# Loading edges and weights ahead of the zeroes, finding shifted keys without DRAM, one table fewer, and the last layer's normalisation on ScalarE

## What was changed

1. Edges and weights are loaded first; then the constants are made; the zeroes are stored by ScalarE's queue once the weights have landed. Combining the weights comes after the plan.
2. The order test and the plan no longer read shifted copies of the pairs from DRAM. Neighbours inside a partition are read from the same tile at an offset of one column, and those across partitions come through two one-column matmuls with shift matrices (`down`, `up`).
3. `slot_rows` is no table of its own but the first SLOTS rows of `sums_in`, and is not zeroed.
4. In the last layer VectorE computes `shift = -mean * rstd`, and ScalarE applies `rstd * x + shift` in four activations per block, in place of four VectorE instructions.

```diff
@@ -144,44 +149,47 @@
 
 
 @contextmanager
-def zero_tables(nc, first, late):
+def zero_tables(nc, s, tables):
 
 
     part = 49
     stored = nc.alloc_semaphore("zeros_stored")
-    late_stored = nc.alloc_semaphore("late_zeros_stored")
-    counts = {stored: 0, late_stored: 0}
+    count = 0
     with nc.sbuf_tensor("zeros", [P, part * W], F32) as zeros:
         with phase(nc, "zero", "cleared") as (block, q):
             @block.vector
             def _(dve):
                 nc.vector.memset(zeros[:, :], 0.0).then_inc(q.cleared, 1)
 
-            @block.sync
-            def _(sp):
-                sp.wait_ge(q.cleared, 1)
-                for sem, tables in ((stored, first), (late_stored, late)):
-                    for table in tables:
-                        rows = table.rearrange("(p r) w -> p (r w)", p=P)
-                        width = rows.shape[1]
-                        for c in range(0, width, part * W):
-                            n_cols = min(part * W, width - c)
-                            sp.dma_start(rows[:, c:c + n_cols], zeros[:, 0:n_cols]).then_inc(sem, 16)
-                            counts[sem] += 1
+            @block.scalar
+            def _(act):
+                nonlocal count
+                act.wait_ge(q.cleared, 1)
+                act.wait_ge(s.weights_loaded, 16 * s.weight_loads)
+                for table in tables:
+                    rows = table.rearrange("(p r) w -> p (r w)", p=P)
+                    width = rows.shape[1]
+                    for c in range(0, width, part * W):
+                        n_cols = min(part * W, width - c)
+                        act.dma_start(rows[:, c:c + n_cols], zeros[:, 0:n_cols]).then_inc(stored, 16)
+                        count = count + 1
 
         def first_done():
             with phase(nc, "zeroed") as (block, q):
-                @block.sync
-                def _(sp):
-                    sp.wait_ge(stored, 16 * counts[stored])
+                @block.scalar
+                def _(act):
+                    act.wait_ge(stored, 16 * count)
 
         yield first_done
-        with phase(nc, "late_zeroed") as (block, q):
-            @block.sync
-            def _(sp):
-                sp.wait_ge(late_stored, 16 * counts[late_stored])
-    nc.clear_and_free_semaphores([stored, late_stored])
+    nc.clear_and_free_semaphores([stored])
     nc.all_engine_barrier()
+
+
+def between_partitions(nc, pe, s, shifted, edge_cols):
+
+
+    nc.tensor.matmul(shifted[:, 0:1], s.down[:, :], edge_cols[:, 0:1], start=True, stop=True)
+    return nc.tensor.matmul(shifted[:, 1:2], s.up[:, :], edge_cols[:, 1:2], start=True, stop=True)
...
+        shifted = ctx.enter_context(nc.psum_tensor("order_shifted", [P, 512], F32))
         row = ctx.enter_context(nc.psum_tensor("order_row", [P, 512], F32))
-        with phase(nc, "order", "padded", "stored", "loaded", "step", "turned") as (block, q):
-            @block.sync
-            def _(sp):
-                sp.dma_start(sorted_pairs.rearrange("(p t) w -> p t w", t=T), s.pairs[:, :, :]).then_inc(q.stored, 16)
-                sp.wait_ge(q.stored, 16)
-                sp.wait_ge(q.padded, 1)
-                sp.dma_start(before[0:1, 1:T, :], sorted_pairs[0:T - 1, :].rearrange("(p t) w -> p t w", p=1)
-                             ).then_inc(q.loaded, 16)
-                sp.dma_start(before[1:P, :, :], sorted_pairs[T - 1:SLOTS - 1, :].rearrange("(p t) w -> p t w", t=T)
-                             ).then_inc(q.loaded, 16)
-
+        with phase(nc, "order", "step", "cols_ready", "shifted", "least_ready", "turned") as (block, q):
             @block.vector
             def _(dve):
                 v = nc.vector
-                v.memset(before[:, :, :], -1).then_inc(q.padded, 1)
-                dve.wait_ge(q.loaded, 32)
                 steps = Steps(dve, q.step)
                 steps.then(v.tensor_copy(key[:, :], s.pairs[:, :, 0]))
-                steps.then(v.tensor_copy(key_before[:, :], before[:, :, 0]))
-                steps.wait()
-                steps.then(v.tensor_tensor(key[:, :], key[:, :], key_before[:, :], ALU.subtract))
-                steps.wait()
-                steps.then(v.tensor_reduce(least[:, :], key[:, :], AX.X, ALU.min))
+                steps.wait()
+                steps.then(v.tensor_copy(edge_cols[:, 1:2], key[:, 0:1]))
+                v.tensor_copy(edge_cols[:, 0:1], key[:, T - 1:T]).then_inc(q.cols_ready, 1)
+                steps.then(v.tensor_tensor(rise[:, 1:T], key[:, 1:T], key[:, 0:T - 1], ALU.subtract))
+                dve.wait_ge(q.shifted, 1)
+                steps.then(v.tensor_tensor(rise[:, 0:1], key[:, 0:1], shifted[:, 0:1], ALU.subtract))
+                steps.wait()
+                v.tensor_reduce(least[:, :], rise[:, :], AX.X, ALU.min).then_inc(q.least_ready, 1)
                 dve.wait_ge(q.turned, 1)
...
-                sp.dma_start(s.pairs[:, :, :], flat.rearrange("(p t) w -> p t w", t=T)).then_inc(q.loaded, 16)
-                sp.wait_ge(q.padded, 2)
-                sp.dma_start(before[0:1, 1:T, :], flat[0:T - 1, :].rearrange("(p t) w -> p t w", p=1)
-                             ).then_inc(q.loaded, 16)
-                sp.dma_start(before[1:P, :, :], flat[T - 1:SLOTS - 1, :].rearrange("(p t) w -> p t w", t=T)
-                             ).then_inc(q.loaded, 16)
-                sp.dma_start(after[0:P - 1, :, :], flat[1:SLOTS - T + 1, :].rearrange("(p t) w -> p t w", t=T)
-                             ).then_inc(q.loaded, 16)
-                sp.dma_start(after[P - 1:P, 0:T - 1, :], flat[SLOTS - T + 1:SLOTS, :].rearrange(
-                    "(p t) w -> p t w", p=1)).then_inc(q.loaded, 16)
                 sp.wait_ge(q.linear, 4)
...
-                v.memset(before[:, :, :], -1).then_inc(q.padded, 1)
-                v.memset(after[:, :, :], -1).then_inc(q.padded, 1)
-                dve.wait_ge(q.loaded, 80)
                 steps = Steps(dve, q.step)
                 steps.then(v.tensor_copy(key[:, :], s.pairs[:, :, 0]))
-                steps.then(v.tensor_copy(key_before[:, :], before[:, :, 0]))
-                steps.then(v.tensor_copy(key_after[:, :], after[:, :, 0]))
+                steps.wait()
+                v.tensor_scalar(edge_cols[:, 0:1], key[:, T - 1:T], 1.0, None, ALU.add).then_inc(q.cols_ready, 1)
+                v.tensor_scalar(edge_cols[:, 1:2], key[:, 0:1], 1.0, None, ALU.add).then_inc(q.cols_ready, 1)
+                dve.wait_ge(q.shifted, 1)
+                steps.then(v.tensor_scalar(beside[:, :], shifted[:, 0:2], -1.0, None, ALU.add))
...
-                steps.then(v.tensor_tensor(same[:, :], key[:, :], key_before[:, :], ALU.is_equal))
-                steps.then(v.tensor_tensor(goes_on[:, :], key[:, :], key_after[:, :], ALU.is_equal))
+                steps.then(v.tensor_tensor(same[:, 1:T], key[:, 1:T], key[:, 0:T - 1], ALU.is_equal))
+                steps.then(v.tensor_tensor(same[:, 0:1], key[:, 0:1], beside[:, 0:1], ALU.is_equal))
+                steps.then(v.tensor_tensor(goes_on[:, 0:T - 1], key[:, 0:T - 1], key[:, 1:T], ALU.is_equal))
+                steps.then(v.tensor_tensor(goes_on[:, T - 1:T], key[:, T - 1:T], beside[:, 1:2], ALU.is_equal))
...
+        with phase(nc, "weight_loads", "x") as (block, q):
             @block.sync
             def _(sp):
                 with nc.allow_non_contiguous_dma(reason="a few biases by partitions"):
                     for sb, dram in loads:
-                        sp.dma_start(sb, dram).then_inc(q.loaded, 16)
-
+                        sp.dma_start(sb, dram).then_inc(loaded, 16)
+
+        s.weights_loaded, s.weight_loads = loaded, len(loads)
+
+        def combine():
+            combine_weights(nc, s, att_rows, scratch, gat_b, skip_b, gat_w_t, pair_sums)
+
+        yield combine
+    nc.clear_and_free_semaphores([loaded])
+    nc.all_engine_barrier()
...
+def spread_of(nc, q, dve, moments, rstd, shift, n, place):
+
+    v = nc.vector
+    dve.wait_ge(q.rstd_ready, n + 1)
+    v.reciprocal(rstd[:, place, :], rstd[:, place, :]).then_inc(q.inverted, 1)
+    dve.wait_ge(q.inverted, n + 1)
+    if begun(n - 2):
+        dve.wait_ge(q.normed, 4 * (n - 1))
+    v.scalar_tensor_tensor(shift[:, place, :], moments[:, place, :, 0], -1.0, rstd[:, place, :], ALU.mult, ALU.mult
+                           ).then_inc(q.shifted, 1)
+
+
+def centre(nc, q, act, rows, to, rstd, shift, n, place):
+
+    act.wait_ge(q.shifted, n + 1)
+    for c in range(4):
+        nc.scalar.activation(to[:, c, 0:D], rows[:, c, :], ACT.Identity, bias=shift[:, place, c:c + 1],
+                             scale=rstd[:, place, c:c + 1]).then_inc(q.normed, 1)
...
+                    if last and live(j - layer - 4):
+                        n, place = j - layer - 4, (slot + layer) % 2
+                        if begun(n - 2):
+                            act.wait_ge(rows_stored[place], 8 * (n - place))
```

(110 more changed lines are left out.)

10 lines of the change are left out of this document (4 added, 6 removed).

## The program it belongs to

```python
def propagate(x, fi, ti, W1, b1, W2, b2):
    h = relu(concat([x[fi], x[ti]]) @ W1 + b1)
    return segment_sum(h @ W2 + b2, ti)

agg = propagate(x, src, dst, *msg) + propagate(x, dst, src, *rev)
x1 = layernorm(x + x + relu(concat([agg, x]) @ upd_W1 + upd_b1) @ upd_W2 + upd_b2)

src, dst = concat([src, arange(n)]), concat([dst, arange(n)])
y = x1
for i in range(3):
    h = (y @ W[i]).reshape(n, 4, 128)
    e = leaky_relu((h * a_src[i]).sum(-1)[src] + (h * a_dst[i]).sum(-1)[dst], 0.2)
    alpha = segment_softmax(e, dst)
    z = segment_sum(alpha[:, :, None] * h[src], dst).mean(axis=1) + b[i]
    y = z + z @ skip_W[i] + skip_b[i]
    if i != 2: y = relu(y)
return layernorm(x1 + y)
```

## The kernel as it stood

| what | value |
|---|---|
| median of 3 runs | 7486.76 us (7473.26 to 7487.08) |
| profiled execution | 7485.84 us, span 7484.1 us |
| busy: PE, DVE, ACT, POOL | 70%, 57%, 27%, 62% |
| zero stores: first issue | 14.72 us; sums_out x9, sums_in x1, slot_rows x8 |
| messages: first gather issued | 276.12 us |
| last layer, 6200 to 6500 us (gathering): busy PE, DVE, ACT, POOL; DMA share | 237.90, 280.99, 142.63, 232.35 us; 0.91 |
| weights loaded in the opening | about 3.3 MB, by their shapes |
| last layer, 7000 to 7300 us (weighing): busy PE, DVE, ACT, POOL | 280.05, 289.76, 43.82, 170.95 us |
| layer 1 weighing, 5500 to 5900 us | 57 blocks |
| layer 2 weighing, 6900 to 7300 us | 58 blocks |

### Its profile

How to read it: one execution, slowest core, us unless ns; L and a number is a source line. 1 busy time by engine, 2 the same in 40 slices (tenths; PEclk the granted TensorE clock), 3 DMA queues, 4 the chain that set the end, 5 groups by cost and what they waited for, 6 DMA issues and landing times. The chain is left out here.

```text
span 7484.1 us, 107155 instructions
## 1 busy us (share of the span) xinstructions
PE 5228.1 (70%) x20515; PEld 2968.0 (40%) x20515; DVE 4244.8 (57%) x11933; ACT 2038.3 (27%) x4740; POOL 4607.0 (62%) x4338
## 2 busy tenths in 40 slices
PE   0265555555648888877765999677399977747997
PEld 0143343434435555544442444344144433323333
DVE  1244444444435555545556666344666659988998
ACT  0122222222223333323321222344122224421111
POOL 0377777777756666657752555777155567733555
PEclk9688888888879999988887999898699989978999
DMA  7444444444436666649972445677144559944554
GB/s 313 60 102 100 98 95 100 99 99 100 96 105 187 181 178 175 177 135 294 299 240 85 151 158 161 203 249 248 64 146 155 160 182 297 298 140 127 155 162 135
DMA packets 829284, 1217.86 MB, mean 163 GB/s; under 512 B 179424, under 2 KB 381126, under 8 KB 826847
## 3 DMA queue, kind: packets, MB, share of 16 engines
q1 hardware_dynamic: 520197, 734.30, 31.5%
q0 software_dynamic: 181984, 248.06, 15.8%
q10 hardware_dynamic: 127008, 234.48, 8.5%
HBM read 703.84 MB, written 560.34 MB: 169 GB/s over the span
## 5 line engine op out<-in xcount | busy, mean ns | idle before, releaser
L1718 POOL DMA_INDIRECT src_rows_g<-x_rows,gidx_g x1176 | 1230.6, 1046 | 389.2 <-issue 338.9
L2202 POOL DMA_INDIRECT x_rows<-rows_n,sidx_n x784 | 797.5, 1017 | 869.3 <-ACT node_scores L2277 527.6
L2233 PE MATMUL p_sum_n<-scaled_n,gat_f 128*128 128x512 f32 x2352 | 1085.8, 605 | 0.0
L757 POOL DMA_INDIRECT sums_out<-rev_rows,ridx x392 | 642.5, 1639 | 228.0 <-issue 149.7
L2316 DVE TENSOR_TENSOR scaled_n<-difference_n,p_wide_n 128x512 f32<-128x512 f32 x1176 | 726.8, 679 | 38.2 <-DMA difference_n<-differences 26.8
L2233 PEld LDWEIGHTS p_sum_n<-scaled_n,gat_f 128*128 128x128 f32 x2352 | 459.3, 195 | 586.9 <-issue 579.1
L2202 POOL DMA_INDIRECT out<-normal_n,sidx_n x392 | 385.4, 983 | 464.2 <-DVE normal_n L1173 367.8
L1408 POOL DMA_INDIRECT slot_rows<-new_rows,places x392 | 396.2, 1011 | 249.5 <-DVE places L1564 115.7
L2218 PE MATMUL p_wide_n<-pieces_n,sel 12*128 12x512 bf16 x1176 | 391.9, 386 | 220.4 <-DMA pieces_n<-pieces_table 133.2
L2267 ACT ACTIVATE new_t_n<-sums_t_n,bias_cols 128x512 f32<-128x512 f32 x294 | 212.1, 722 | 1222.7 <-DVE sums_t_n L2337 1222.7
L958 DVE TENSOR_TENSOR hidden<-hid,b_edge 128x256 f32<-128x256 f32 x392 | 166.5, 425 | 662.0 <-PE hid L850 662.0
(11 more groups left out here) (323 smaller groups left out, 10473.6 us busy)
## 6 DMA issues: line engine op xcount, KB each, us to landing
alone_in_g<-x_first_t SPq DMA_DIRECT2D x294, 256.0 KB
differences<-difference_g ACTq DMA_DIRECT2D x294, 256.0 KB
difference_n<-differences SPq DMA_DIRECT2D x294, 256.0 KB
ends_t_n<-nodes_t SPq DMA_DIRECT2D x294, 256.0 KB, 3.3
x_rows<-alone_rows_g ACTq DMA_DIRECT2D x196, 272.0 KB
hidden_before_t<-hid_cols SPq DMA_DIRECT2D x98, 512.0 KB, 3.7
hidden_before<-hidden_before_t SPq DMA_DIRECT2D x98, 512.0 KB, 3.9
nodes_t<-ends_next_n ACTq DMA_DIRECT2D x196, 256.0 KB
```

What stands on the lines that cost most here:

```text
L757: pool.indirect_dma_start(sums_out[:, :], bass.IndirectOffsetOnAxis(ap=ridx[:, half, k:k + 1], axis=0), rev_rows[:, half, k, :], None, com ...
L1718: pool.indirect_dma_start(rows[:, slot, c, :], None, x_rows[:, :], bass.IndirectOffsetOnAxis(ap=gidx[:, slot, c:c + 1], axis=0)).then_inc( ...
L2202: pool.indirect_dma_start(table[:, :], bass.IndirectOffsetOnAxis(ap=sidx[:, slot, c:c + 1], axis=0), normal[:, slot, c, :] if last else ro ...
L2233: mm = nc.tensor.matmul(p_sum[place][:, :], s.gat_f[:, layer, h * D:(h + 1) * D], scaled[:, place, h, :], start=False, stop=h == HEADS - 1)
```

## Forecast, written ahead of the run

Transfers were taken to bound the opening, GpSimd layer 2's gathering, and TensorE its weighing once VectorE was relieved. 7486.8 - 142 (opening) - 36 (weighing) = 7309 us, range 7265 to 7355 us.

## Timing with the edit

The edit saved 2.8% of the run time.

The kernel with the change takes 7274.7 us (median of 4 runs, 7269.24 to 7279.31) against 7481.07 us before in the same comparison; the ratio is 0.9724, 95% interval 0.9708 to 0.9741. The profiled execution has a span of 7276.7 us against 7484.1 us, 207.4 us less, at about the same mean granted clock (0.892 and 0.891).

The account below looks back on a forecast made before the run.

Parts of the forecast that it names:

- the largest term: Opening: first gather of the messages comes at about 134 us instead of 276.1 us, 142 us saved.
- the term of the weighing loop: Weighing of layer 2: 0.37 us less per block over 98 blocks, 36 us saved.
- The zeroes: Opening: at 0.40 MB/us the remaining half takes 68 us, done at about 127 us, after weights at about 58 us.
- The end of the opening: Order test, plan and combining the weights, some 45 us, fit under the zeroes; first gather at about 134 us.
- Gathering of layer 2: GpSimd is busy or issuing all the time, so four VectorE instructions less per block give nothing; ScalarE has room.
- Weighing of layer 2: VectorE leads at 6.90 us per block; after the change TensorE leads, at about 6.53 us per block.
- What VectorE gave up: Weighing of layer 2: VectorE gives up about 1.1 us per block, less 0.1 for the new bias.
- The strongest way to the other side: Both loops: ScalarE's chain 1.2 us per block longer, 235 us; opening gains only 80 us: 7640 us; given little chance.

## Review

### Why the prediction was right, and where it was wrong

The forecast was 7309 us, with a range of 7265 to 7355 us; 7274.7 us was measured. The direction and the largest term held; the term of the weighing loop was half of what was measured, and for a wrong reason. The misses were 35.2 us too little for the weighing loop, 4.3 us too little for the opening and 9.8 us for a drain that the forecast left out; the kernel before was also 5.7 us faster in this comparison than the 7486.8 us from which the forecast had started. That the time stayed inside the range is in part luck: without the 9.8 us of the drain it would have been 7264.9 us, at its very edge.

The main cause is the opening. The first gather of the messages came at 276.1 us before and comes at 129.8 us after, 146.3 of the 207.4 us by which the profiled span shrank. 142 us had been forecast. Its parts, each run alone or together in the kernel before: leaving out one zeroed table of 27.3 MB brought the first gather forward by 63.9 us and the whole to 7414.0 us; taking the neighbouring keys in SBUF, with no copies through DRAM, brought it forward by 54.4 us and the whole to 7428.8 us; both together by 116.7 us, to 7363.8 us. The remaining 29.6 us are, by difference, the new order of the loads, which was not run alone.

- The zeroes. The forecast took 0.40 MB/us for them, from the whole stretch with its weights, which made 68 us of one table. In the kernel before one table less brought 63.9 us, which is 0.43 MB/us. The Trainium skill, DMA: Bandwidth & Descriptors, section Specifications, gives 435 GB/s as the ceiling of the path to SBUF. The trace agrees: the stretches of 8 and 10 us in which the zeroes filled the transfer engines moved 406 to 434 GB/s, and none went above it. In the kernel after the zeroes ran from 52 us to about 121 us, 69 us, with the plan's stores among them and a thin end. So the 68 us came out about right there, by a rate that was too low and an end that had not been foreseen, and the zeroes began 6 us before the forecast 58 us.
- The end of the opening. The forecast had the order test, the plan and the combining of the weights fit under the zeroes, which alone would set the end at 127 us. They only just fitted. The last zeroes landed at about 121 us, and the combining ended at 121.9 us, because the plan's three stores landed only after 20.8 us among the zeroes (1.5 us in the kernel before, with no zeroes moving) and kept the next phase waiting. Both ends fell together, and the first gather came 4 us earlier than the forecast 134 us.
- Gathering of layer 2. That four VectorE instructions less per block give nothing held for the loop: 527.3 us before and after and 524.0 us with the normalisation back on VectorE, GpSimd busy or issuing all the time. The forecast left out the drain behind it. There no gather is left to hide the chain, and the last blocks go to and fro between VectorE's moments and bias and ScalarE's square root and four activations (1.65 us for the four, against 1.11 us on VectorE), every 4.25 us in place of 3.47 us. VectorE may not overwrite the totals of two blocks back before ScalarE has normalised them, and in the last blocks it waited 1.87 us each for that. Nine blocks in place of seven and a half were left when the last gather was issued. The stretch from the last gather to the first widening matmul grew from 152.1 to 161.9 us; with the normalisation back on VectorE it was 155.0 us.
- Weighing of layer 2. Here a step failed. The forecast said that TensorE leads the weighing of layer 1 at 7.02 us per block, so that TensorE, with 0.49 us less of turning matmuls, would stop layer 2 at 6.53 us, a gain of 36 us. Layer 2 runs at 6.13 us per block and gained 71.2 us; with the normalisation back on VectorE it took 664.8 us again. TensorE leads in neither. With one of four heads' matmuls left out in the kernel after, some 0.9 us of TensorE per block, the weighings of layers 0, 1 and 2 took 672.5, 670.6 and 591.6 us, against 674.9, 673.6 and 594.6 us. What holds layers 0 and 1 is a loop of waits: VectorE may not fill the next store indices before the store of two blocks back has landed (148.3 of 400 us of waiting in layer 1), and the scan, ScalarE's copies and the next store hang on that. With four index tiles in place of two this wait was gone, both layers fell from 674.9 and 673.6 us to 619 us, and the whole to 7190.2 us. The limit taken over from layer 1 was thus not one of TensorE, and layer 2 does not have it: there VectorE waited 2.0 of 400 us for a store. TensorE's own limit in layer 1 was seen in that run, 6.38 us per block; less the 0.49 us of turning matmuls that layer 2 does not have, it would be some 5.9 us there, an estimate, below the 6.13 us measured.
- What VectorE gave up. The forecast had 1.0 us per block, from the 1.1 us of the four instructions less 0.1 us for the bias. VectorE's busy time fell from 6.66 us (386.38 us by 58 blocks) to 5.82 us (378.20 by 65), so by 0.84 us; the bias took 0.16 us (10.6 us by 65). The period fell from 6.86 to 6.13 us, by 0.73 us, and what it holds beside the busy time rose from 0.20 to 0.31 us. It is still busy 94.6% of the stretch, and taking work from TensorE does not help, so VectorE most likely still leads; no run took more work from it.

What misled was TensorE's busy time, 385.87 of 400 us in layer 1 before. The Trainium skill, Perfetto Trace Analysis, section Identifying the Most-Contended Engine, states that the busy share of matmuls is no good measure of how close TensorE is to its roofline. The runs agree: with a quarter of the heads' matmuls left out, TensorE was still shown busy 376.92 of 400 us in layer 2, and the loop ran no faster. The sign that counted was VectorE's wait for a store, 150.9 us in the same stretch, where VectorE was busy 248.65 us: the two fill the 400 us.

The strongest way to the other side was ScalarE lengthening both loops by 1.2 us per block and stores starved by the zeroes, which would leave 80 us of the opening's gain. The first did not come: ScalarE was busy 166.48 of 400 us in the weighing and 220.99 of 300 us in the gathering, and cost only in the drain. The second came in small: stores did land late among the zeroes, 20.8 us, and yet the opening gained 146.3 us.

### What to carry to other kernels

A limit read off a sister loop holds only if it is known what leads there. Find the engine whose busy time and one wait fill the stretch, and follow that wait round, before an engine that merely looks busy is named; a run with less work on the suspect, and one with the wait taken away, settled it here. In an opening, count the bytes that stand ahead of the first useful load: a table that need not be zeroed, and neighbours read in SBUF, were worth more here than the change of a loop that runs 98 times. Work moved off the leading engine can lengthen the chain of the blocks that drain behind the loop, here by 9.8 us against 71.2 us gained in the other loop.

### What the runs showed of the hardware

- Loading the two edge lists, 0.4 MB, takes 18.9 us with no other transfer of the kernel running (1.81 us to 20.66 us), at a DMA share of 0.06 and about 20 GB/s, where the zeroes reach 430 GB/s at a share of 1.00. The share is one sixteenth, as it would be with one of the sixteen engines at work. The lists go to 127 partitions. The Trainium skill, DMA: Bandwidth & Descriptors, section Why a DMA increments its semaphore by 16 and not by 1, states that a transfer to 127 partitions uses one engine and one to 128 partitions sixteen. The share of 0.06 agrees; no run here changed the number of partitions. The shifted copies of the kernel before, also of 127 partitions, ran at the same share of 0.06 during their 34.3 us of waiting.
- With fewer matmuls, those that were left took longer. The 128x512 matmuls of the head sums took 596 ns each in layer 2 with four heads and 640 ns with three. The granted clock of the stretch was 1.00 (2.4 GHz throughout) with four and 0.94 (a mean of 2.4 GHz and some time at 1.2 GHz) with three, where TensorE stood idle a little more between its matmuls (23 of 400 us in place of 5); 596 ns by 0.94 is 634 ns, so the clock accounts for most of it. That is one reason why the busy time fell by only 0.28 us per block (from 6.08 to 5.80 us), with 0.9 us of matmuls gone.
- Three stores of 392 KB, 98 KB and 2 bytes, issued on another queue while the zeroes filled the transfer engines, held SyncE for 20.8 us until they had landed. With no zeroes moving the same three held it for 1.5 us in the kernel before, and for 1.7 us in the kernel before with only the order test and the plan changed.
